# One 512-column matmul call in place of four 128-column calls in column groups, for the pair sums of layer 0

## The chip, the cores and the metric

The kernel runs on one NeuronCore of one Trainium2 chip. The metric is the device time of one execution in microseconds (us), the median of several runs. Five engines matter: TensorE (PE, with its weight loads shown apart as PEld), VectorE (DVE), ScalarE (ACT), GpSimd (POOL) and SyncE (SP), which only issues DMAs here.

## The reference, cut to what matters

A recommender tower: 2048 rows, 16 embedding lookups of 256 elements each, three layers of pairwise interaction, and a three-layer perceptron on top.

```python
e = jnp.stack([tbl_0[ids[:, 0]], ..., tbl_15[ids[:, 15]]], axis=1)      # (2048, 16, 256)
xk = x = e
for i in range(3):
    z = jnp.einsum('bfe,bge->bfge', x, xk).reshape(B_, 256, E_)         # all pairs f, g
    z = jnp.einsum('bcl,oc->bol', jnp.swapaxes(...), Ws[i]) + bs[i]     # 256 pairs -> 16 outputs
    z = jnp.sum(jax.nn.relu(z), axis=-1)                                # sum over the 256 elements
    xk = jnp.broadcast_to(z[:, :, None], (B_, 16, 256))
h = jnp.concatenate([z0, z1, z2, dense_ctx], axis=1)                    # 48 + 16 features
y = relu(relu(h @ W_top1 + b_top1) @ W_top2 + b_top2) @ W_top3
```

As the kernel does it, the roles are turned: the 256 elements are what PE contracts over in `w0_sb`, pairs of fields lie along the free axis, and layer 0's sum runs over pairs (f, g). The change is in that last sum alone.

## The kernel before

The 2048 rows are 16 blocks of 128 rows, and one loop of 17 frames handles them as a pipeline: frame b does most of block b, the end of blocks b-1 and b-2, and the start of block b+1. Each engine has its program written out by hand in a fixed order, and semaphores join them; nothing is scheduled by a tool. The same loop stands once for PE, once for ACT and once for DVE; POOL has a loop of its own.

For a block, POOL gathers embedding rows by indirect DMA (16 gathers of 128 rows) and forms products inside a quarter of the fields (`intra`, called i0 and i1 after the half it serves). PE transposes the rows into `t_ps` (tiles named by quarter and half, as tile (2,0)); ACT copies them to `xt`. DVE multiplies quarters with each other into `prod` (units u0 to u5), ACT squares `xt` into `sq`. PE contracts each of these parts with `w0_sb` (`contract`): eight calls of 512 (for `intra` 384) columns, in four column groups of 32 output partitions, into one bank of `z_ps`. Two parts share a bank, so a block has five banks, k = 0 to 4: (u0,u1), (u2,sq), (i0,i1), (u3,u4), (u5).

For each bank ACT applies bias and relu (`rectify`, into `relu0`), and then PE sums over pairs (`sum_pairs`, the place of the change): a bank of 128 partitions x 512 holds 4 column groups x 2 units x 16 outputs along partitions and 4 pairs x 128 rows along the free axis. A selection matrix `sel0_sb` adds the partitions up, and all five banks accumulate into `zs_ps`. The third bank has 384 columns. When the fifth is in, ACT copies the sums to `zs_sb` (`move_zs`), PE adds the parts that are left and turns rows onto partitions (`fold_z0`), and ACT copies layer 0's 16 outputs to `z_all` (`move_z0`). Only then can DVE form layer 1's products for this block (`outer`).

The order around the change, in frame b:

```python
# PE:  ... transpose_tile(b, 2, 1), sum_pairs(b - 1, 4), fold_z0(b - 1), transpose_tile(b, 3, 0),
#          contract(b, "u0"), form_feat(b - 2), contract(b, "u1"), mlp_in(frame, "mlp_a"),
#          sum_pairs(b, 0), contract(b, "i0"), ...
#          contract(b, "i1"), sum_pairs(b, 1), contract(b, "u3"), sum_pairs(b, 2),
#          contract(b, "u4"), transpose_tile(b + 1, 1, 1), sum_pairs(b, 3)
# ACT: ... copy_tile(b, 2, 1), move_zs(b - 1), sum_outer (4 rows), move_z0(b - 1),
#          copy_tile(b, 3, 0), move_feat(b - 2), rectify(b, 0), mlp_in(frame, "mlp_a"),
#          sum_outer (12 rows), copy_tile(b, 3, 1), ...
```

From frame 5 on, steps of the perceptron for the blocks before stand in between (`mlp_in`). Its last step leaves a row of 512 results in `y_row`, which SP stores.

Of the kernel before, what the change touches and what calls it, by code (L numbers as in the profile page):

```python
# [12 lines left out]
P = 128  # L13
NF = 16
# [5 lines left out]
GROUPS = 4  # L20
# [23 lines left out]
def build(nc, tables, ids, w0t, w12t, bias0, bias12, dense, w1, b1, w2, b2, w3,  # L44
# [9 lines left out]
    with ExitStack() as ctx:  # L54
# [15 lines left out]
        zs_sb = sb("zs_sb", [P, P])  # L70
# [6 lines left out]
        y_row = sb("y_row", [1, MC])  # L77
# [8 lines left out]
        fold_sb = sb("fold_sb", [P, NF])  # L86
# [91 lines left out]
        def _(sp):  # L178
# [14 lines left out]
            for t in range(NT):  # L193
                sp.wait_ge(turn_moved, mlp_turn(t, MLP_STEPS - 1) + 1)
                sp.dma_start(y_out[:, t * MC:(t + 1) * MC], y_row[:, :]).then_inc(stored, 16)
# [102 lines left out]
        def _(act):  # L298
# [33 lines left out]
            def move_zs(b):  # L332
                if not 0 <= b < NB:
                    return
                act.wait_ge(summed, pair_no(b, NPAIRS - 1) + 1)
                act.activation(zs_sb[:, :], zs_ps[:, 0:P], ACT.Copy).then_inc(zs_moved, 1)

            def move_z0(b):
                if not 0 <= b < NB:
                    return  # L340
                act.wait_ge(folded, b + 1)
                act.activation(z_all[:, b % 2, 0, :], zs_ps[:, P:P + NF], ACT.Copy).then_inc(z_ready, 1)
# [26 lines left out]
            def mlp_move(t, i):  # L369
                act.wait_ge(turn_ready, mlp_turn(t, i) + 1)  # L370
                if t == 0 and i == 0:
                    act.wait_ge(mlp_loaded, 16 * MLP_LOADS)
                if i < M1:
# [5 lines left out]
                else:  # L379
                    if t > 0:  # L380
                        act.wait_ge(stored, 16 * t)
                    act.activation(y_row[:, :], turn_ps[0:1, :], ACT.Copy).then_inc(turn_moved, 1)
# [47 lines left out]
        def _(pe):  # L430
# [48 lines left out]
            def sum_pairs(b, k):  # L479
# [6 lines left out]
                n = INTRA * 2 // GROUPS if k == PAIR_INTRA else GROUPS  # L486
                for c in range(n):
                    mm = pe.matmul(zs_ps[c * GR:(c + 1) * GR, 0:P], sel0_sb[:, SEL_OF_PAIR[k], :],  # L488
                                   relu0[:, m % 2, c * P:(c + 1) * P],
                                   start=(k == 0), stop=(k == NPAIRS - 1), skip_group_check=True)  # L490
                mm.then_inc(summed, 1)

            def fold_z0(b):
                if not 0 <= b < NB:
                    return
                pe.wait_ge(zs_moved, b + 1)
                pe.matmul(zs_ps[:, P:P + NF], zs_sb[:, :], fold_sb[:, :], start=True, stop=True).then_inc(folded, 1)
# [143 lines left out]
```

## Time and profile before

| | us |
|---|---|
| median of 3 runs | 780.59 (779.26 to 784.76) |
| the profiled execution | 783.77 |
| its span in the trace | 782.0 |

The profiled execution lies 3.2 us above the median, and 1.8 us of it lie outside the span. The page lists busy times and idle gaps of each engine; the trace behind it holds every instruction with its start. A frame takes about 43 us. In a row of the trace, the bracket at the end is the idle time of that engine ahead of the instruction and what ended it; "remote" means that no instruction seen by the trace ended it.

### The profile page before, as it was taken

What the parts mean: (1) busy time and instruction counts of PE and PEld (TensorE: products, weight loads), DVE (VectorE), ACT (ScalarE), POOL (GpSimd) and SP (SyncE); (2) the same over time, 40 slices, a digit from 0 to 9 for tenths busy, and PEclk for the clock granted to TensorE, in tenths of its full rate; (3) what the DMA queues carried; (4) which work ended last, traced back from release to release, by engine and by line L of the source; (5) the groups of instructions that cost most, each with busy time, mean ns of one, the idle gap of its engine ahead of it and who ended that gap; (6) DMA issues with size and microseconds to landing.
All of it is one profiled execution on the core that took longest, in us unless ns stands there. A gap on an engine that the chain in (4) does not pass through costs nothing.

```text
span 782.0 us, 10339 instructions
## 1 busy us (share of the span) xinstructions
PE 539.8 (69%) x3904; PEld 196.5 (25%) x3904; DVE 575.3 (74%) x262; ACT 463.5 (59%) x1357; POOL 457.4 (58%) x351
## 2 busy tenths in 40 slices
PE   2404867585767867678877678678867778788427
PEld 1101322232222222223222222223222223232102
DVE  1704996969788796978798887969796878888220
ACT  1003376747485676866575856767675747767751
POOL 6772575747677575756577776757675763333000
PEclk9956979889898989899998989899989778899757
DMA  5331011111111111211111121111111110000000
GB/s 136 99 106 42 14 55 41 55 55 54 55 47 56 32 57 32 58 48 55 55 55 55 41 57 36 57 30 54 52 55 55 55 55 1 1 1 1 0 0 0
DMA packets 14185, 35.39 MB, mean 45 GB/s; under 512 B 5348, under 2 KB 5732, under 8 KB 14120
## 3 DMA queue, kind: packets, MB, share of 16 engines
q0 software_dynamic: 12288, 33.57, 15.0%
q1 hardware_dynamic: 1848, 1.17, 0.6%
q8 instruction: 31, 0.51, 0.3%
q14 instruction: 18, 0.15, 0.1%
HBM read 34.71 MB, written 0.01 MB: 44 GB/s over the span
## 4 chain that ended last, share of the span: by engine, by line
PE 38%; ACT 33%; issue 10%; DVE 9%; another core or an unknown queue 8%; POOL 2%; DMA 1%; ACTq 0%; DVEq 0%
PE z_ps L473 22%; ACT outer L358 21%; DVE prod L245 7%; PE turn_ps L506 6%; ACT xt L310 4%; ACT sq L318 4%; PE t_ps L444 3%; ACT relu L329 2%; DVE outer L268 2%; POOL x_rows L205 2%; PE turn_ps L539 2%; PE turn_ps L535 2%; PE zs_ps L488 2%; PE turn_ps L543 1%
## 5 line engine op out<-in xcount | busy, mean ns | idle before, releaser
L245 DVE TENSOR_TENSOR prod<-t_ps,xt 128x2048 f32<-128x2048 f32 x192 | 430.3, 2284 | 158.3 <-ACT xt L310 84.0
L217 POOL TENSOR_TENSOR intra<-xt 128x1536 f32<-128x1536 f32 (+2 forms) x90 | 211.2, 2377 | 171.2 <-ACT xt L310 168.9
L205 POOL DMA_INDIRECT x_rows<-in_tbl,ids_u x256 | 245.6, 959 | 85.0 <-issue 71.4
L358 ACT ACTIVATE outer<-outer,bias_sb 128x256 f32<-128x256 f32 x512 | 252.2, 496 | 2.4 <-DVE outer L268 2.4
L473 PE MATMUL z_ps<-prod,w_sb 128*32 128x512 f32 x1536 | 225.3, 665 | 22.5 <-DVE prod L245 19.9
L329 ACT ACTIVATE relu<-z_ps,bias_sb 128x512 f32<-128x512 f32 (+1 forms) x80 | 53.1, 664 | 174.1 <-remote 85.2
L444 PE MATMUL t_ps<-ident,x_rows 128*128 128x128 f32 x512 | 96.5, 319 | 85.4 <-ACT xt L310 49.8
L268 DVE TENSOR_TENSOR outer<-y_ps,z_all 128x2048 f32<-128x2048 f32 x64 | 143.4, 2282 | 15.5 <-ACT outer L358 8.4
L310 ACT ACTIVATE xt<-t_ps 128x512 f32<-128x512 f32 x128 | 75.0, 586 | 52.1 <-PE t_ps L444 19.4
L444 PEld LDWEIGHTS t_ps<-ident,x_rows 128*128 128x128 f32 x512 | 65.3, 162 | 145.0 <-issue 105.6
L488 PE MATMUL zs_ps<-relu,sel_sb 128*32 128x128 f32 x608 | 34.7, 285 | 96.0 <-ACT relu L329 70.5
L358 ACT ACTIVATION_READ_ACCUMULATOR outer<-outer,bias_sb 128x1 f32 x512 | 97.2, 190 | 0.0
L473 PEld LDWEIGHTS z_ps<-prod,w_sb 128*32 128x32 f32 x1536 | 53.0, 117 | 116.2 <-issue 109.0
L318 ACT ACTIVATE sq<-xt 128x2048 f32<-128x2048 f32 x32 | 61.0, 1906 | 0.0
L506 PE MATMUL turn_ps<-xt,w_sb 128*32 128x512 f32 x256 | 51.4, 946 | 3.8 <-ACT h L377 3.8
L473 PE MATMUL z_ps<-intra,w_sb 128*32 128x384 f32 x512 | 48.7, 498 | 0.0
L488 PEld LDWEIGHTS zs_ps<-relu,sel_sb 128*32 128x32 f32 x608 | 14.3, 108 | 135.6 <-ACT relu L329 92.9
L473 PE MATMUL z_ps<-sq,w_sb 128*32 128x512 f32 x256 | 34.6, 663 | 0.0
L539 PE MATMUL turn_ps<-h,w_sb 128*128 128x512 f32 x64 | 31.2, 632 | 1.6 <-ACT h L377 0.8
L348 ACT ACTIVATE yt_sb<-turn_ps 128x512 f32<-128x512 f32 x16 | 9.6, 597 | 28.0 <-PE turn_ps L506 28.0
L535 PE MATMUL turn_ps<-feat,w_sb 64*128 64x512 f32 x32 | 22.0, 774 | 2.7 <-ACT h L374 2.3
L473 PEld LDWEIGHTS z_ps<-intra,w_sb 128*32 128x32 f32 x512 | 16.7, 112 | 22.5 <-issue 22.1
(25 smaller groups left out, 123.3 us busy)
## 6 DMA issues: line engine op xcount, KB each, us to landing
x_rows<-in_tbl,ids_u POOLq DMA_INDIRECT x256
w_sb<-in_w SPq DMA_DIRECT2D x1, 512.0 KB
ids_sb<-in_ids SPq DMA_DIRECT2D x1, 128.0 KB, 2.1
feat<-in_dense SPq DMA_DIRECT2D x1, 128.0 KB
w_sb<-in_w SPq DMA_DIRECT2D x1, 128.0 KB
ident<-in_identity SPq DMA_DIRECT2D x1, 64.0 KB, 1.9
w_sb<-in_w0t SPq DMA_DIRECT2D x1, 64.0 KB
out_y<-y_row SPq DMA_DIRECT2D x4, 2.0 KB
```

Source lines behind the costliest of these rows:

```text
L205: pool.indirect_dma_start(out=x_rows[:, par, f, :], out_offset=None, in_=tables[f], in_offset=bass.IndirectOffsetOnAxis(ap=ids_u[:, NF * b ...
L217: pool.tensor_tensor(intra[:, pair, :, :, at:at + n], x[:, :, :, 0:n], x[:, :, :, d * P:d * P + n], ALU.mult).then_inc(intra_done, 1)
L245: dve.tensor_tensor(prod[:, m % PROD_RING, half, :].rearrange("p (f g s) -> p f g s", f=QF, g=QF), t_ps[:, TBANK[q, half], :, :].unsqueeze ...
L268: dve.tensor_tensor(outer[:, k, :, :].rearrange("p o (f g) -> p o f g", f=NF), y.unsqueeze(3).to_broadcast([P, OP, NF, NF]), z_all[:, b % ...
L310: act.activation(xt[:, b % 2, half, q * QF:(q + 1) * QF, :], t_ps[:, TBANK[q, half], :, :], ACT.Copy).then_inc(copied, 1)
L318: act.activation(sq[:, half, :], xt[:, b % 2, half, :, :].rearrange("p f s -> p (f s)"), ACT.Square).then_inc(squared, 1)
L329: act.activation(relu0[:, m % 2, 0:n], z_ps[:, m % 2, 0:n], ACT.Relu, bias=bias0_sb[:, :]).then_inc(rectified, 1)
L358: act.activation(outer[:, k, i, :], outer[:, k, i, :], ACT.Relu, bias=bias12_sb[:, layer - 1, o:o + 1], accum_out=z_all[:, b % 2, layer, o ...
L444: mm = pe.transpose(t_ps[:, TBANK[q, half], i, :], x_rows[:, par, q * QF + i, half * P:(half + 1) * P], ident[:, :])
L473: mm = pe.matmul(z_ps[j * GR:(j + 1) * GR, m % 2, 0:n], w0_sb[:, half, slot, :], src[:, half, j * n:(j + 1) * n], start=(slot == 0 and hal ...
L488: mm = pe.matmul(zs_ps[c * GR:(c + 1) * GR, 0:P], sel0_sb[:, SEL_OF_PAIR[k], :], relu0[:, m % 2, c * P:(c + 1) * P], start=(k == 0), stop= ...
L506: mm = pe.matmul(turn_ps[c * GR:(c + 1) * GR, :], w12_sb[:, half, :], xt[:, b % 2, half, c * QF:(c + 1) * QF, :], start=(half == 0), stop= ...
```

## The change

Each `sum_pairs` becomes one call over the whole bank: 32 output partitions, 512 columns (384 for the third bank), in the first column group alone. The four pairs that lie along the free axis are then no longer added by PE's accumulation into separate groups of partitions, but stay side by side: `zs_ps` holds 16 x 512 sums in place of 128 x 128. So `move_zs` copies 16 x 512, and `fold_z0` becomes four calls that accumulate, each with 128 of these columns as weights. `fold_sb` is a 16 x 16 identity. `y_row` is gone: the perceptron's result goes into the first row of `h1`, and the wait for the store of the group before moves from the last perceptron step to the first.

```diff
-        zs_sb = sb("zs_sb", [P, P])
+        zs_sb = sb("zs_sb", [NF, GROUPS, P])
...
-        y_row = sb("y_row", [1, MC])
...
-        fold_sb = sb("fold_sb", [P, NF])
+        fold_sb = sb("fold_sb", [NF, NF])
...
-                sp.dma_start(y_out[:, t * MC:(t + 1) * MC], y_row[:, :]).then_inc(stored, 16)
+                sp.dma_start(y_out[:, t * MC:(t + 1) * MC], h1[0:1, 0, :]).then_inc(stored, 16)
...
-                act.activation(zs_sb[:, :], zs_ps[:, 0:P], ACT.Copy).then_inc(zs_moved, 1)
+                act.activation(zs_sb[:, :, :].rearrange("p c s -> p (c s)"), zs_ps[0:NF, :],
+                               ACT.Copy).then_inc(zs_moved, 1)
...
-                act.activation(z_all[:, b % 2, 0, :], zs_ps[:, P:P + NF], ACT.Copy).then_inc(z_ready, 1)
+                act.activation(z_all[:, b % 2, 0, :], zs_ps[:, 0:NF], ACT.Copy).then_inc(z_ready, 1)
...
+                if i == 0 and t > 0:
+                    act.wait_ge(stored, 16 * t)
...
-                    if t > 0:
-                        act.wait_ge(stored, 16 * t)
-                    act.activation(y_row[:, :], turn_ps[0:1, :], ACT.Copy).then_inc(turn_moved, 1)
+                    act.activation(h1[0:1, 0, :], turn_ps[0:1, :], ACT.Copy).then_inc(turn_moved, 1)
...
-                n = INTRA * 2 // GROUPS if k == PAIR_INTRA else GROUPS
-                for c in range(n):
-                    mm = pe.matmul(zs_ps[c * GR:(c + 1) * GR, 0:P], sel0_sb[:, SEL_OF_PAIR[k], :],
-                                   relu0[:, m % 2, c * P:(c + 1) * P],
-                                   start=(k == 0), stop=(k == NPAIRS - 1), skip_group_check=True)
-                mm.then_inc(summed, 1)
+                n = INTRA * 2 // GROUPS * P if k == PAIR_INTRA else BANK
+                pe.matmul(zs_ps[0:GR, 0:n], sel0_sb[:, SEL_OF_PAIR[k], :], relu0[:, m % 2, 0:n],
+                          start=(k == 0), stop=(k == NPAIRS - 1), skip_group_check=True).then_inc(summed, 1)
...
-                pe.matmul(zs_ps[:, P:P + NF], zs_sb[:, :], fold_sb[:, :], start=True, stop=True).then_inc(folded, 1)
+                for c in range(GROUPS):
+                    mm = pe.matmul(zs_ps[:, 0:NF], zs_sb[:, c, :], fold_sb[:, :],
+                                   start=(c == 0), stop=(c == GROUPS - 1))
+                mm.then_inc(folded, 1)
```

No instruction changes its place; calls become fewer or more where they stand. At the end of a block on PE, between the transposes of tile (2,1) and those of tile (3,0), there stands before:

```order
L488 MATMUL zs_ps<-relu,sel_sb 32x128 [waits rectified]
L488 MATMUL zs_ps<-relu,sel_sb 32x128 x3
L497 MATMUL zs_ps<-fold_sb,zs_sb 128x16 [waits zs_moved]
L444 MATMUL t_ps<-ident,x_rows 128x128 [waits multiplied,copied,gathered13]
L444 MATMUL t_ps<-ident,x_rows 128x128 x3
```

And now, at the same place:

```order
L487 MATMUL zs_ps<-relu,sel_sb 32x512 [waits rectified]
L495 MATMUL zs_ps<-fold_sb,zs_sb 128x16 [waits zs_moved]
L495 MATMUL zs_ps<-fold_sb,zs_sb 128x16 x3
L444 MATMUL t_ps<-ident,x_rows 128x128 [waits multiplied,copied,gathered13]
L444 MATMUL t_ps<-ident,x_rows 128x128 x3
```

Four calls of 128 columns have become one of 512, and one fold four, all ahead of the transposes. Over the whole program PE has 2250 calls before and 2074 now.

## Rows read from the trace of the kernel before

**Rows 1.** The page: busy times; the chain that ended last, by engine

```profile
PE 539.8 (69%) x3904; PEld 196.5 (25%) x3904; DVE 575.3 (74%) x262; ACT 463.5 (59%) x1357; POOL 457.4 (58%) x351
...
PE 38%; ACT 33%; issue 10%; DVE 9%; another core or an unknown queue 8%; POOL 2%; DMA 1%; ACTq 0%; DVEq 0%
```

**Rows 2.** Groups by line and shape: busy us, mean ns, idle before

```profile
L336 ACT ACTIVATE zs_sb<-zs_ps 128x128 f32<-128x128 f32 x16 | 4.4, 277 | 1.4 <-PE zs_ps L488 0.5
...
L382 ACT ACTIVATE y_row<-turn_ps 1x512 f32<-1x512 f32 x4 | 2.3, 587 | 7.6 <-PE turn_ps L543 7.6
```

**Rows 3.** PE in order of time, frame 6: start us, us, what

```profile
306.61 0.43 PE L488 MATMUL zs_ps<-relu,sel_sb 128*32 128x128 f32 x8 [1.58 <-ACT relu L329]
307.44 0.40 PE L497 MATMUL zs_ps<-fold_sb,zs_sb 128*128 128x16 f32 x2 [0.40 <-ACT zs_sb L336]
307.68 0.63 PE L444 MATMUL t_ps<-ident,x_rows 128*128 128x128 f32 x4
308.24 1.92 PE L473 MATMUL z_ps<-prod,w_sb 128*32 128x512 f32 x16
...
310.56 1.92 PE L473 MATMUL z_ps<-prod,w_sb 128*32 128x512 f32 x16 [0.17 <-DVE prod L245]
```

**Rows 4.** ACT in order of time, the same frame

```profile
302.95 0.58 ACT L310 ACTIVATE xt<-t_ps 128x512 f32<-128x512 f32 x1
...
307.11 0.28 ACT L336 ACTIVATE zs_sb<-zs_ps 128x128 f32<-128x128 f32 x1
...
312.55 0.69 ACT L329 ACTIVATE relu<-z_ps,bias_sb 128x512 f32<-128x512 f32 x1 [1.86 <-PE z_ps L473]
313.58 0.69 ACT L374 ACTIVATE h<-turn_ps,b_sb 128x512 f32<-128x512 f32 x1 [0.34 <-PE turn_ps L535]
```

**Rows 5.** PE, the last matmuls of the program: four records, 512 columns, one output column

```profile
777.92 1.88 PE L543 MATMUL turn_ps<-h,w_sb 128*1 128x512 f32 x4 [0.78 <-ACT h L377]
```

**Rows 6.** ACT's copy of tile (3,1), in frames 2, 5, 6, 8 and 12

```profile
148.50 0.60 ACT L310 ACTIVATE xt<-t_ps 128x512 f32<-128x512 f32 x1 [3.02 <-remote]
...
279.32 0.60 ACT L310 ACTIVATE xt<-t_ps 128x512 f32<-128x512 f32 x1 [0.80 <-PE t_ps L444]
...
322.17 0.60 ACT L310 ACTIVATE xt<-t_ps 128x512 f32<-128x512 f32 x1 [2.00 <-remote]
...
409.00 0.60 ACT L310 ACTIVATE xt<-t_ps 128x512 f32<-128x512 f32 x1 [0.29 <-PE t_ps L444]
...
579.04 0.60 ACT L310 ACTIVATE xt<-t_ps 128x512 f32<-128x512 f32 x1 [1.51 <-remote]
```

**Rows 7.** ACT earlier in frame 2, and POOL's last gather ahead of 322.17

```profile
129.31 0.58 ACT L310 ACTIVATE xt<-t_ps 128x512 f32<-128x512 f32 x1
...
138.90 0.69 ACT L329 ACTIVATE relu<-z_ps,bias_sb 128x512 f32<-128x512 f32 x1 [1.86 <-PE z_ps L473]
...
319.61 0.95 POOL L205 DMA_INDIRECT x_rows<-in_tbl,ids_u  x1 [0.30 <-issue]
```

**Rows 8.** Third and fourth bank: PE in frame 6, ACT in frames 5, 6 and 14

```profile
339.14 0.42 PE L488 MATMUL zs_ps<-relu,sel_sb 128*32 128x128 f32 x6 [2.75 <-issue]
339.38 1.54 PE L473 MATMUL z_ps<-prod,w_sb 128*32 128x512 f32 x7
...
300.40 0.69 ACT L329 ACTIVATE relu<-z_ps,bias_sb 128x512 f32<-128x512 f32 x1 [0.83 <-PE z_ps L473]
...
338.51 0.58 ACT L329 ACTIVATE relu<-z_ps,bias_sb 128x384 f32<-128x384 f32 x1 [4.31 <-remote]
342.82 0.69 ACT L329 ACTIVATE relu<-z_ps,bias_sb 128x512 f32<-128x512 f32 x1 [1.77 <-PE z_ps L473]
...
681.04 0.58 ACT L329 ACTIVATE relu<-z_ps,bias_sb 128x384 f32<-128x384 f32 x1 [0.60 <-PE z_ps L473]
```

**Rows 9.** PE's contraction of u0 in frame 5

```profile
265.25 3.34 PE L473 MATMUL z_ps<-prod,w_sb 128*32 128x512 f32 x16
```

**Rows 10.** Stretches: us, busy (x) of PE, PEld, DVE, ACT, POOL; granted clock, DMA share, GB/s

```profile
266.00:268.00 2.00, 2.00 (x15) 0.22 (x5) 2.00 (x2) 0.90 (x4) 1.84 (x3) 0.50 0.00 0
```

More of the change, by code:

```diff
@@ L607 @@
     sel0 = np.zeros((GROUPS, 2, NF, 3, GR), np.float32)
-    fold = np.zeros((GROUPS, 2, NF, NF), np.float32)
     for u in range(2):
@@ L614 @@
         sel0[:, 1, o, 1, o] = 1.0
-        fold[:, 0, o, o] = 1.0
     arrays = {f"tbl_{f}": a[f"tbl_{f}"] for f in range(NF)}
@@ L630 @@
         "sel0": sel0.reshape(P, 3, GR),
-        "fold": fold.reshape(P, NF),
+        "fold": np.eye(NF, dtype=np.float32),
     }
```

## The prediction

> **What bounds the kernel now.** I read the busy times first: no engine is busy for more than 74% of the span, and the chain that ended last passes through all of them, PE 38% and ACT 33% [rows 1]. So the kernel is bound by a loop of waits between engines, and a longer step costs only where that loop runs through it. The timelines of each engine, frame by frame, show the loop.
>
> At a block's end PE runs the fifth pair sum, waits for ACT's copy, folds, transposes tile (3,0) and contracts u0 and u1, with at most 0.17 us of waiting for DVE ahead of u1 [rows 3]. ACT's first relu of the frame waits for u1 (1.86 us) and ACT's next twelve sums come behind it [rows 4]. So a delay at the block's end reaches that relu nearly whole.
>
> Whether it reaches the frame's end is decided at ACT's copy of tile (3,1). In ten frames ACT waits there, though the transposes it needs were long done [rows 6]. The copy starts a fixed time after the copy of tile (1,1), which is what starts POOL's products and gathers: 302.95 to 322.17 and 129.31 to 148.50 are both 19.2 us, and 1.6 us separate it from the end of POOL's last gather (319.61 + 0.95) [rows 4, 6, 7]. It doesn't move with ACT's own work: where a perceptron step puts 1.0 us more on ACT behind the relu [rows 4], the wait is 2.00 and not 3.02 [rows 6]. The profile doesn't say what holds ACT ("remote"), but that it keeps step with the gathers is plain. A second hold of this kind stands at the third bank's relu, 4.31 us long in frame 6 and gone (0.60) in frame 14, when POOL has no gathers left [rows 8].
>
> **What a pair sum costs.** A record of 512 columns takes its place in PE for 0.43 us, though it has one output column only: four records take 1.88 from first start to last end, so with an end latency of 0.59 (1.88 less three steps of 0.43) two take 0.43 + 0.59 = 1.02 [rows 5]. A call of `sum_pairs` is two records now. Before, its eight records share PE four at a time and end after 0.43 [rows 3]. So the result comes 0.59 later. As for the work behind it on PE: six records held it for 0.24 (339.14 to 339.38) [rows 8], and eight cost the same; two whole records hold it for 0.86, and 0.64 where the bank has 384 columns. That is 0.62 more, and 0.40 more for the third bank.
>
> **Which of the five sums show.** The first (behind the relu at 312.55) and the fourth are hidden: behind them come transposes that ACT collects later, the (3,1) ones among them, and PE has 1.58 us of idle time ahead of the fifth [rows 3]. The second is hidden in frames with the hold at the third bank's relu: PE idles 2.75 us there before the third sum [rows 8], against 0.62. Cover gone, it costs 0.62: so in frames 14 and 15. The third has no cover, since u4 and ACT's fourth relu wait behind it. That relu waits 1.77 in frame 6, where PE pauses inside u4, and 0.83 in frame 5 without a pause [rows 8]; six frames are like the one and seven like the other. I count 0.40 in those six, nothing in the seven with a pause, which is longer than 0.40, and 0.62 + 0.40 in frames 14 and 15 (no hold there): 2.4 + 2.0 = 4.4 us. If the pauses cover nothing it is 7 x 0.40 = 2.8 more.
>
> **The block's end.** The fifth sum gives 0.59. `move_zs` goes from 0.28 [rows 4] to a copy 512 wide, nearest the `y_row` copy of 0.587, also of few partitions [rows 2]: 0.31 more. The fold has two records now and eight then, each with its own load of 128 weights; transposes have such loads too, and four take 0.63, so a step is some 0.11 ((0.63 - 0.29)/3, with the latency left when the fold's 0.40 is taken as one step and an end) [rows 3]: six steps are 0.66. Bounds for the fold are 0 (all weight loads hidden) and 1.3 (at half clock); I take 0.66 since its neighbours run so. Together 1.56 us, or 1.39 where u1 waited 0.17 for DVE.
>
> The Trainium skill (TensorEngine Tiling (Array Packing), Key Properties) says that a change of tiling mode drains TensorE; a fold from 16 partitions would add one such change. In this trace the change from the transposes (128 wide) to u0 (32 wide) shows none: the transposes end at 308.31 and u0 starts at 308.24 [rows 3]. By the rule, taking 0.29 for a drain, the sum below would be some 2.6 us more.
>
> Now the cover, frame by frame. The wait at tile (3,1) is 2.4 to 3.1 in frames 1 to 4, of which one stands, about 2.0 in frames 6 and 9, 1.51 in 12: there 1.56 or 1.39 is hidden whole. It is about 0.8 in frames 5 and 10 and 0.29 in 8 [rows 6]: 0.8 + 0.8 + 1.3 = 2.9 us show. Frames 7, 11, 13, 14 and 15 have no wait: 4 x 1.56 + 1.39 = 7.6. In 13 and 14 the fold already runs at the lower clock: 1.3 more. In the last frame the four ACT sums ahead of `move_z0` hide the fold, and 0.9 shows. Sum 12.7 us.
>
> **The rest** costs nothing. The wait for the store now stands ahead of the first perceptron step of a group; the store was issued some 20 us (tail) to 40 us earlier. If that cover were gone, ACT's whole queue would stand behind it. The smaller `fold_sb` load and the shared `h1` row change no step.
>
> **Sum.** 4.4 + 12.7 = 17.1 us on the profiled 783.77, so 800.9; that run lies 3.2 above the median of 780.59, which becomes **797.7**. The forecast with its own bounds (fold, u4's pauses) is 790 to 806.
>
> **Rivals.**
>
> *All of it shows.* If the holds at tile (3,1) move with ACT instead of with the gathers, the block's end costs about 1.5 in 15 frames (22.5) plus 0.9 and 1.3, and the third sum 0.40 in thirteen frames plus 2.0: 32 us, **812**. Against it stands the 2.00 in place of 3.02.
>
> *Not slower: PE's clock stays up.* In seven frames u0 takes about 3.3 instead of 1.92 us [rows 3, 9], and the granted clock there is 0.50, the 1.2 GHz level [rows 10]; ahead of it PE was idle for some 1.6 and 0.40 around the fifth sum, as in frame 6 [rows 3], where u0 took 1.92. With longer sums and fold, PE has more work in these very gaps. If the clock then held in all seven, 7 x 1.4 = 9.9 us come back, and the 1.3 for slow folds: 17.1 - 11.2 leaves +5.9, **786.5**, within 1%. It decides from six of the seven on. That frame 6 has the same gaps and full clock shows that the gaps alone don't set it; and the copy between sum and fold makes one gap longer. The Trainium skill (TensorE: Matmul & The Clock Gate, Part 1) says that sustained activity releases the throttle, which speaks for this rival.
>
> *PE's pauses in u4 change.* PE has 2250 calls before and 2074 after, and the pauses fall where some sequence on PE runs dry, in seven frames. Were they gone, the fourth relu would wait 0.83 instead of 1.77 [rows 8]: about 0.94 x 7 = 6.6 us back, **791**. They could as well fall elsewhere: 805 or so. With the clock's gain as well it would be 780, and a little faster than now if a pause of several us goes.
>
> **How the numbers follow.** 1% is 7.8 us, about what a measurement of this kernel can tell from no change. Chances: forecast 0.55 (above 788.4 for nearly all of its range), all shows 0.15, clock up 0.12, pauses gone 0.12 (791 is above 788.4), clock and pauses together 0.06, of which 0.04 end faster by over 1%. So slower 0.82, same 0.14, faster 0.04. The range for 8 in 10 reaches from the clock rival to the case in which all shows: 786 to 812.
>
> **What would show it.** In the changed trace a `sum_pairs` call should take 1.0 us with two records; `move_zs` 0.59; the fold some 1.05 with eight records; u0 should start 1.5 us later behind the fifth relu than now, with no wait for DVE ahead of u1; the waits at tile (3,1) should shrink by 1.4 to 1.6 and vanish where they were smaller; the 19.2 us from tile (1,1) to tile (3,1) should stay in frames 1 to 4, 6, 9 and 12. I am wrong if the 19.2 us grow there (all shows), if u0 takes 1.9 in nearly all frames (clock), or if one record of 512 columns in one column group takes less than 0.43.

## The result, and the profile after

The changed kernel takes 788.68 us (median of 10 runs) against 780.45 us (median of 10 runs of the kernel before beside it). The ratio is 1.0114, with a 95% interval of 1.0072 to 1.0157: **slower by 1.1%, some 8.9 us**. (This ratio and those further on are taken over the executions within 1.5% of the shortest of their kernel, so they differ a little from quotients of the medians, here 1.0105.) The forecast said slower by 17.1 us. The profiled run of the changed kernel took 787.93 us with a span of 786.1, only 4.1 us over the span before: the traced run of the kernel before was 3.2 us above its median, so what the two traces show side by side adds up to 4.1 us, not to 8.9.

First the page of the changed kernel: busy times, and the chain that ended last.

```profile
PE 563.9 (72%) x3552; PEld 202.3 (26%) x3552; DVE 575.7 (73%) x262; ACT 468.3 (60%) x1357; POOL 456.4 (58%) x351
...
PE 42%; ACT 31%; DVE 10%; another core or an unknown queue 9%; issue 7%; POOL 1%; DMA 1%; ACTq 0%
```

PE is busy 24 us longer than in [rows 1] with 352 records fewer, and has a larger share of the chain. Its mean granted clock rose from 0.863 to 0.891.

Next the block's end on PE in frame 6, the answer to [rows 3].

```profile
305.15 1.04 PE L487 MATMUL zs_ps<-relu,sel_sb 128*32 128x512 f32 x2 [0.95 <-ACT relu L328]
306.87 1.06 PE L495 MATMUL zs_ps<-fold_sb,zs_sb 16*128 16x16 f32 x8 [0.68 <-ACT zs_sb L335]
307.86 0.66 PE L444 MATMUL t_ps<-ident,x_rows 128*128 128x128 f32 x4
308.45 1.92 PE L473 MATMUL z_ps<-prod,w_sb 128*32 128x512 f32 x16
...
310.53 1.92 PE L473 MATMUL z_ps<-prod,w_sb 128*32 128x512 f32 x16
```

The sum takes 1.04 us instead of 0.43, the fold 1.06 instead of 0.40, and u1 no longer waits for DVE. The idle time ahead of the sum went from 1.58 to 0.95, since the longer fourth sum fills it; that ahead of the fold went from 0.40 to 0.68.

ACT in the same frame, the answer to [rows 4], with its copy of tile (3,1), the answer to the 322.17 of [rows 6], and its third and fourth relus, the answer to [rows 8].

```profile
301.50 0.57 ACT L309 ACTIVATE xt<-t_ps 128x512 f32<-128x512 f32 x1
...
306.23 0.59 ACT L335 ACTIVATE zs_sb<-zs_ps 16x512 f32<-16x512 f32 x1 [0.66 <-PE zs_ps L487]
...
312.52 0.69 ACT L328 ACTIVATE relu<-z_ps,bias_sb 128x512 f32<-128x512 f32 x1 [1.61 <-PE z_ps L473]
...
320.79 0.60 ACT L309 ACTIVATE xt<-t_ps 128x512 f32<-128x512 f32 x1 [0.67 <-PE t_ps L444]
...
336.43 0.58 ACT L328 ACTIVATE relu<-z_ps,bias_sb 128x384 f32<-128x384 f32 x1 [3.62 <-issue]
...
340.31 0.69 ACT L328 ACTIVATE relu<-z_ps,bias_sb 128x512 f32<-128x512 f32 x1 [1.33 <-PE z_ps L473]
```

From the copy of tile (1,1) to the first relu it is 11.02 us (312.52 - 301.50) against 9.60 (312.55 - 302.95): 1.42 more. From that copy to tile (3,1) it is 19.29, as before the 19.22; the wait there fell from 2.00 to 0.67. So the 1.4 us are there, and here the wait at tile (3,1) swallows them. At the third and fourth relus ACT waits 3.62 and 1.33, where it was 4.31 and 1.77 [rows 8].

Where the wait was too short or u0 slow, they show. Three more of these copies, in frames 2, 3 and 7:

```profile
150.08 0.60 ACT L309 ACTIVATE xt<-t_ps 128x512 f32<-128x512 f32 x1 [1.63 <-PE t_ps L444]
...
193.47 0.58 ACT L309 ACTIVATE xt<-t_ps 128x512 f32<-128x512 f32 x1
...
365.63 0.58 ACT L309 ACTIVATE xt<-t_ps 128x512 f32<-128x512 f32 x1
```

In frame 2 the wait of 3.02 became 1.63, 1.39 less. In frames 3 and 7 nothing is left of it.

I set the two traces beside each other by stretches that begin and end at ACT's copies and relus, summed over frames 1 to 15 (us, from the start times of these rows):

| stretch | before | after | change | forecast |
|---|---|---|---|---|
| start of the program to copy (1,1) of frame 1 | 86.41 | 89.18 | +2.77 | 0 |
| copy (1,1) to the copy of tile (3,1) | 294.27 | 303.68 | +9.41 | +11.8 |
| copy of tile (3,1) to the second relu | 177.70 | 172.44 | -5.26 | 0 |
| second relu to the fourth (over the third bank) | 129.59 | 124.80 | -4.79 | +4.4 |
| fourth relu to the next copy (1,1) | 35.71 | 35.72 | +0.01 | 0 |
| last fourth relu to the end | 58.32 | 60.28 | +1.96 | +0.9 |

The loss up to tile (3,1) came about much as forecast; 10 us of gains in two stretches were not in the forecast at all. Split at the third bank's relu, the way from the second relu to the third goes from 68.1 to 61.9 us, and from there to the fourth from 61.5 to 63.0, of which 2.1 are in frames 14 and 15. So the gain behind the second relu is all in the hold at the third bank's relu, which the prediction took as given.

Groups of PE's instructions by line (busy us, mean ns of one, idle time before them) of the kernel before show what is better there:

```profile
L473 PE MATMUL z_ps<-prod,w_sb 128*32 128x512 f32 x1536 | 225.3, 665 | 22.5 <-DVE prod L245 19.9 <-issue 2.0
L506 PE MATMUL turn_ps<-xt,w_sb 128*32 128x512 f32 x256 | 51.4, 946 | 3.8 <-ACT h L377 3.8
L488 PE MATMUL zs_ps<-relu,sel_sb 128*32 128x128 f32 x608 | 34.7, 285 | 96.0 <-ACT relu L329 70.5 <-issue 25.5
```

The same groups of the changed kernel:

```profile
L473 PE MATMUL z_ps<-prod,w_sb 128*32 128x512 f32 x1536 | 219.1, 629 | 14.5 <-DVE prod L244 12.4 <-issue 2.1
L487 PE MATMUL zs_ps<-relu,sel_sb 128*32 128x512 f32 (+1 forms) x160 | 81.5, 592 | 85.4 <-ACT relu L328 64.5 <-issue 20.4 <-DVE prod L244 0.5
L506 PE MATMUL turn_ps<-xt,w_sb 128*32 128x512 f32 x256 | 49.1, 909 | 3.2 <-ACT h L379 3.2
```

Contractions and `form_yt`, which the change leaves alone, run 4 to 5% faster a record (629 for 665, 909 for 946). And the waits ahead of the sums that the profile puts down to nothing ("issue") fell from 25.5 to 20.4 us. They are no pauses of PE's own: in all eleven of the kernel before the sum starts 0.05 us behind the end of one of ACT's relus, in ten of them the third bank's, as in frame 6 (338.51 + 0.58 = 339.09, and the sum at 339.14 [rows 8]). They are the hold at the third bank's relu once more, seen from PE.

So there were two theories for the shortfall to tell apart. **The clock**: longer sums fill PE's idle stretches, and the clock rises. **The calls**: PE has 176 matmul calls fewer, and waits and pauses get shorter. The third question was whether the wait at tile (3,1) covers the block's end at all as the prediction said.

### The profile page after: what moved, and what is told of

Same layout as the page of the kernel before. It is cut to its first block, busy times and chain, and to the rows that moved or that the text cites. A ratio compares the mean times of both kernels' runs of the same rounds, so it can differ in the third digit from the quotient of the medians.

```text
span 786.1 us, 9635 instructions
## 1 busy us (share of the span) xinstructions
PE 563.9 (72%) x3552; PEld 202.3 (26%) x3552; DVE 575.7 (73%) x262; ACT 468.3 (60%) x1357; POOL 456.4 (58%) x351
## 4 chain that ended last, share of the span: by engine, by line
PE 42%; ACT 31%; DVE 10%; another core or an unknown queue 9%; issue 7%; POOL 1%; DMA 1%; ACTq 0%
PE z_ps L473 21%; ACT outer L358 19%; DVE prod L244 6%; PE turn_ps L506 6%; PE zs_ps L487 5%; PE t_ps L444 4%; ACT xt L309 4%; ACT sq L317 4%; DVE outer L267 3%; ACT relu L328 3%; PE turn_ps L539 2%; PE turn_ps L535 1%; PE zs_ps L495 1%; POOL x_rows L204 1%
## 5 line engine op out<-in xcount | busy, mean ns | idle before, releaser
L473 PE MATMUL z_ps<-prod,w_sb 128*32 128x512 f32 x1536 | 219.1, 629 | 14.5 <-DVE prod L244 12.4
L267 DVE TENSOR_TENSOR outer<-y_ps,z_all 128x2048 f32<-128x2048 f32 x64 | 143.4, 2282 | 18.5 <-ACT z_all L342 10.3
L487 PE MATMUL zs_ps<-relu,sel_sb 128*32 128x512 f32 (+1 forms) x160 | 81.5, 592 | 85.4 <-ACT relu L328 64.5
L444 PEld LDWEIGHTS t_ps<-ident,x_rows 128*128 128x128 f32 x512 | 62.5, 156 | 143.3 <-issue 92.2
L309 ACT ACTIVATE xt<-t_ps 128x512 f32<-128x512 f32 x128 | 74.7, 583 | 40.1 <-PE t_ps L444 19.6
L473 PE MATMUL z_ps<-intra,w_sb 128*32 128x384 f32 x512 | 61.3, 500 | 0.0
L506 PE MATMUL turn_ps<-xt,w_sb 128*32 128x512 f32 x256 | 49.1, 909 | 3.2 <-ACT h L379 3.2
L487 PEld LDWEIGHTS zs_ps<-relu,sel_sb 128*32 128x32 f32 x160 | 12.5, 108 | 127.2 <-ACT relu L328 84.4
L473 PE MATMUL z_ps<-sq,w_sb 128*32 128x512 f32 x256 | 33.0, 636 | 0.0
L495 PE MATMUL zs_ps<-fold_sb,zs_sb 16*128 16x16 f32 x128 | 17.3, 263 | 10.8 <-ACT zs_sb L335 10.8
```

Of the source, the lines that this page charges most:

```text
L267: dve.tensor_tensor(outer[:, k, :, :].rearrange("p o (f g) -> p o f g", f=NF), y.unsqueeze(3).to_broadcast([P, OP, NF, NF]), z_all[:, b % ...
L309: act.activation(xt[:, b % 2, half, q * QF:(q + 1) * QF, :], t_ps[:, TBANK[q, half], :, :], ACT.Copy).then_inc(copied, 1)
L444: mm = pe.transpose(t_ps[:, TBANK[q, half], i, :], x_rows[:, par, q * QF + i, half * P:(half + 1) * P], ident[:, :])
L473: mm = pe.matmul(z_ps[j * GR:(j + 1) * GR, m % 2, 0:n], w0_sb[:, half, slot, :], src[:, half, j * n:(j + 1) * n], start=(slot == 0 and hal ...
L487: pe.matmul(zs_ps[0:GR, 0:n], sel0_sb[:, SEL_OF_PAIR[k], :], relu0[:, m % 2, 0:n], start=(k == 0), stop=(k == NPAIRS - 1), skip_group_chec ...
L506: mm = pe.matmul(turn_ps[c * GR:(c + 1) * GR, :], w12_sb[:, half, :], xt[:, b % 2, half, c * QF:(c + 1) * QF, :], start=(half == 0), stop= ...
```

## The experiments

A ratio stands to the kernel before, with its 95% interval. Microseconds behind it are the ratio less one, times 780.

### The four calls back, in one column group

```diff
-                pe.matmul(zs_ps[0:GR, 0:n], sel0_sb[:, SEL_OF_PAIR[k], :], relu0[:, m % 2, 0:n], ...
+                for c in range(n):
+                    mm = pe.matmul(zs_ps[0:GR, c * P:(c + 1) * P], sel0_sb[:, SEL_OF_PAIR[k], :],
+                                   relu0[:, m % 2, c * P:(c + 1) * P], ...
```

> The changed kernel, but each pair sum is four calls of 128 columns again, all of them in column group 0: the same columns one after the other, as many matmul calls as before the change. The question is what bears the change's time: columns that no longer run four groups at a time, or the number of calls. Theory A (a column costs PE its time wherever it stands, the calls themselves cost little): as the changed kernel, 1.007 to 1.016 of the kernel before, and a fifth sum of about 1.0 us. Theory B (the changed kernel came out cheaper than forecast because PE has 176 calls fewer to run through): the sums cost their 0.6 us each and the calls as before on top, 1.018 to 1.03, and the third-bank waits of ACT are as long as before the change.

Measured: 807.82 us, **1.0306** [1.0256, 1.0355]. PE at the block's end in frame 7:

```profile
357.57 1.06 PE L488 MATMUL zs_ps<-relu,sel_sb 128*32 128x128 f32 x8 [0.94 <-ACT relu L328]
359.31 1.06 PE L498 MATMUL zs_ps<-fold_sb,zs_sb 16*128 16x16 f32 x8 [0.68 <-ACT zs_sb L335]
```

ACT's relus of the second, third and fourth banks in frame 9 of this version:

```profile
473.32 0.69 ACT L328 ACTIVATE relu<-z_ps,bias_sb 128x512 f32<-128x512 f32 x1 [1.36 <-PE z_ps L473]
478.32 0.58 ACT L328 ACTIVATE relu<-z_ps,bias_sb 128x384 f32<-128x384 f32 x1 [4.31 <-remote]
482.64 0.69 ACT L328 ACTIVATE relu<-z_ps,bias_sb 128x512 f32<-128x512 f32 x1 [1.78 <-PE z_ps L473]
```

The same three in frame 9 of the changed kernel:

```profile
461.41 0.69 ACT L328 ACTIVATE relu<-z_ps,bias_sb 128x512 f32<-128x512 f32 x1 [1.15 <-PE z_ps L473]
466.43 0.58 ACT L328 ACTIVATE relu<-z_ps,bias_sb 128x384 f32<-128x384 f32 x1 [4.33 <-remote]
469.90 0.69 ACT L328 ACTIVATE relu<-z_ps,bias_sb 128x512 f32<-128x512 f32 x1 [0.92 <-PE z_ps L473]
```

Theory B, a little above its range: the sum and the fold take the same time as in the changed kernel (1.06 each, for 1.04 and 1.06), so the columns cost what they cost, and yet 224 more calls make the program 1.9% slower, some 15 us. Little of that is direct time of the sums. In frame 9 the fourth relu waits 1.78, and 0.92 in the changed kernel. Over frames 1 to 15 the way from the second relu to the third is 68.9 us, as before the change (68.1), where the changed kernel has 61.9; from there to the fourth it is 64.0 (63.0). So the hold at the third bank's relu is as long again as before, which theory B said. From tile (1,1) to tile (3,1) it is 8.5 us more than in the changed kernel, from there to the second relu 7.2 more, and u0 takes over 3 us in seven frames, as before the change, and not in four (`form_yt` runs at 982 ns a record). **Fewer calls are a gain that the change brings along**, in these two traces in that hold and in the clock. A call brings its weight loads with it; the two were not run apart. The prediction had the calls as the rival on PE's pauses, at a chance of 0.12, but priced it at the fourth relu, and inside u4.

### The block's end alone

```diff
+                if k == NPAIRS - 1:
+                    for c in range(GROUPS):
+                        pe.matmul(zs_ps[c * GR:(c + 1) * GR, P:BANK], sel0_sb[:, 0, :],
+                                  relu0[:, m % 2, P:BANK], start=False, ...)
...
-                act.activation(zs_sb[:, :], zs_ps[:, 0:P], ACT.Copy).then_inc(zs_moved, 1)
+                act.activation(zs_sb[:, :], zs_ps[:, :], ACT.Copy).then_inc(zs_moved, 1)
...
+                for _ in range(GROUPS):
+                    mm = pe.matmul(zs_ps[:, P:P + NF], zs_sb[:, 0:P], fold_sb[:, :], ...)
```

`y_row` is gone here too, as in the change.

> The kernel before with the costs of the block's end alone: ahead of the fifth sum's calls four calls of 384 columns more, one in each column group, that add columns nobody uses (extra work, no part of the computation); move_zs copies 128x512 in place of 128x128; the fold is run four times over. The sums 1 to 4 stay as they are. Theory A (the block's end shows as far as the hold at tile (3,1) does not cover it, and the rest of the sums is hidden): from the copy of tile (1,1) to the first relu +1.3 to 1.6 us a frame, the waits at tile (3,1) shorter by as much, and 1.006 to 1.016 of the kernel before. Theory B (most of the change's time comes from the sums of the other banks): 1.000 to 1.005. Theory C (nothing is covered, and all of it shows): 1.025 or more.

Measured: 807.39 us, **1.0292** [1.0245, 1.0340], some 23 us. The profiled run is the shortest of its runs (800.77). PE's block end in frame 7 there:

```profile
352.30 0.85 PE L487 MATMUL zs_ps<-relu,sel_sb 128*32 128x384 f32 x8 [1.57 <-ACT relu L328]
352.97 0.40 PE L491 MATMUL zs_ps<-relu,sel_sb 128*32 128x128 f32 x8
354.09 1.56 PE L501 MATMUL zs_ps<-fold_sb,zs_sb 128*128 128x16 f32 x8 [0.72 <-ACT zs_sb L335]
355.49 1.09 PE L443 MATMUL t_ps<-ident,x_rows 128*128 128x128 f32 x4
356.52 3.64 PE L472 MATMUL z_ps<-prod,w_sb 128*32 128x512 f32 x16
```

By its size this is theory C, but not by its mechanism. In frames at the full clock the first relu comes 1.38 us later (10.98 after the copy of tile (1,1), 9.60 before), and the wait at tile (3,1) takes it up: in frame 6 it is 0.78 instead of 2.00, and that copy comes 19.38 us after tile (1,1). What theory A left out is the clock: idle stretches of 1.57 and 0.72 us stand here one behind the other, and fold, transposes and u0 behind them take up to 1.9 times as long (1.56, 1.09 and 3.64 us, for 1.07, 0.63 and 1.93 in its frame 6). Seven frames have some of this, as many as have a slow u0 in the kernel before, but they lose more: it is 16.24 us to the first relu in the longest, and over all frames 21 us go beyond 10.98 each, where the kernel before has 13 beyond 9.60. **The longer block's end costs clock beside its own 1.4 us.** Which part of it does, the copy that lengthens the idle stretch ahead of the fold (0.72 for 0.40) or the longer sum and fold, was not run apart. In the changed kernel the longer fourth sum makes the first of the two stretches shorter again.

### The hidden sums alone, and one of them

Here and in the two that follow, the call behind the chosen sums is:

```diff
+                if k in (0, 1, 3):
+                    mm = pe.matmul(zs_ps[0:GR, P:BANK], sel0_sb[:, 0, :],
+                                   relu0[:, m % 2, P:BANK], start=False, ...)
```

> The kernel before with one more call of 384 columns in column group 0 behind the sums 1, 2 and 4 of each block (extra work, no part of the computation), so that these three hold PE some 0.6 us longer, as the change makes them; the block's end and the third sum stay as they are. Theory A (they are hidden, and PE's fuller stretches give back some of its clock): 0.990 to 1.002 of the kernel before. Theory B (hidden, but no effect on the clock): 1.000 to 1.004, with the time from relu to relu as before. Theory C (not hidden): 0.6 us in each of some 45 places, or 15 if only the second shows: 1.011 to 1.035.

Measured: 777.19 us, **0.9932** [0.9904, 0.9959], with the clock at 0.894 and `form_yt` at 807 ns a record: theory A. Work was added, and the program is 5 us faster. u0 runs at full clock (1.92 us) in every frame. The next run has the call behind the fourth sum only (`if k == 3`):

> The kernel before with one more call of 384 columns in column group 0 behind the fourth sum alone (extra work, no part of the computation). It lies in PE's idle stretch of 1.58 us ahead of the fifth sum and shortens it to about 0.95, as the change does with its longer fourth sum. Theory A (u0's lower clock comes from these idle stretches, and filling this one keeps the clock up): u0 1.92 us and copy (1,1) to first relu 9.6 in all frames, in place of 11 to 12.5 in seven, and 0.990 to 0.998 of the kernel before. Theory B (the gain with three such calls came from the other two, at the second and third relu): u0 slow in about as many frames as now, 0.998 to 1.003.

Measured: 772.70 us, **0.9913** [0.9875, 0.9952]; again A. Frame 7 of the kernel before, where u0 is slow, has these rows on PE:

```profile
349.03 0.42 PE L488 MATMUL zs_ps<-relu,sel_sb 128*32 128x128 f32 x8 [1.58 <-ACT relu L329]
349.85 0.40 PE L497 MATMUL zs_ps<-fold_sb,zs_sb 128*128 128x16 f32 x2 [0.40 <-ACT zs_sb L336]
...
350.66 3.41 PE L473 MATMUL z_ps<-prod,w_sb 128*32 128x512 f32 x16
```

And frame 7 with one more call behind the fourth sum:

```profile
347.56 0.43 PE L488 MATMUL zs_ps<-relu,sel_sb 128*32 128x128 f32 x8 [0.95 <-ACT relu L329]
348.38 0.40 PE L500 MATMUL zs_ps<-fold_sb,zs_sb 128*128 128x16 f32 x2 [0.40 <-ACT zs_sb L336]
...
349.19 1.92 PE L473 MATMUL z_ps<-prod,w_sb 128*32 128x512 f32 x16
```

The sum, the fold and u0 are the same instructions. What differs ahead of them is the added call, and with it the idle time ahead of the sum, 0.95 instead of 1.58; u0 takes 1.92 instead of 3.41, and the granted clock is 1.00 over it (349.20 to 351.10), the 2.4 GHz level, instead of 0.54 (350.70 to 354.00), most of it at 1.2 GHz. All fifteen frames take 9.59 to 10.04 us to the first relu; before, seven take 10.95 to 12.45. From tile (3,1) to the second relu it is 166.2 us in all, 11.5 less than before. (The profiled run is the shortest of its twelve, 768.25.) The rule on which the prediction's clock rival drew, that sustained activity releases the throttle (the Trainium skill, TensorE: Matmul & The Clock Gate, Part 1), agrees with these rows.

### The third sum alone

```diff
-                if k in (0, 1, 3):
+                if k == 2:
```

> The kernel before with one more call of 384 columns in column group 0 behind the third sum alone (extra work, no part of the computation): the third sum's term of the change by itself. Theory A (what shows without gathers, some 1.07 us a frame at the fourth relu, is mostly taken up by the hold at the third bank's relu): 0.998 to 1.006. Theory B (it shows in all frames as it does without gathers): 15 x 1.0 us, 1.015 to 1.022.

Measured: 782.91 us, **1.0033** [0.9995, 1.0070]: theory A, some 2.6 us, and not clear of nothing. The added call is more than the change gives the third sum: in frames 14 and 15, which have no hold, the fourth relu waits 1.97 here and 1.33 before, 0.64 more, where the prediction has 0.40 for the third sum and 0.62 for the second. The 1.07 us at the fourth relu that the expectation names are the second and third sums together (0.62 + 0.40).

Added up, the three parts give 22.8 - 5.3 + 2.6 = 20.1 us, near the 23.9 of the version with four calls; all of these add calls. The changed kernel takes calls away, and is at 8.9.

### Without the gathers

```diff
-                    if b + 2 < NB:
-                        gather(b + 2, 2 * pair)
-                        gather(b + 2, 2 * pair + 1)
...
-                    pe.wait_ge(gathered[par][q], GATHER * (b // 2 + 1))
+                    pe.wait_ge(gathered[par][q], GATHER)
```

> The kernel before without the gathers of blocks 2 to 15 (left out: those blocks compute on the rows of blocks 0 and 1). POOL has its products only. Theory A (the waits at tile (3,1) and at the third bank's relu are held by POOL's gathers): both waits are gone or under 1 us in all frames, and the time is 0.92 to 0.97 of the kernel before. Theory B (they belong to POOL's products or to something else): both waits stay within 0.5 us, 0.99 to 1.01.

> The changed kernel without the gathers of blocks 2 to 15, to be set against the kernel before without them. Theory A (the holds cover a part of the block's end; without them all of it shows): 22 to 32 us slower than that kernel. Theory B (the cover isn't theirs): 6 to 12 us slower, as with the gathers. Theory C (what decides is TensorE's clock, which falls in pauses; without holds there are fewer): under 15 us slower, with u0 at full clock in nearly all frames of both kernels.

Measured: 681.75 us (0.8681 [0.8643, 0.8718] of the kernel before, and below theory A's range) and 735.88 us, so **54 us** lie between them, where with gathers it is 8.9. ACT in frame 3 of the kernel before, without gathers: the copies of tiles (1,1) and (3,1), and the relus of the second, third and fourth banks.

```profile
145.24 0.58 ACT L307 ACTIVATE xt<-t_ps 128x512 f32<-128x512 f32 x1
...
161.32 0.57 ACT L307 ACTIVATE xt<-t_ps 128x512 f32<-128x512 f32 x1
...
174.78 0.69 ACT L326 ACTIVATE relu<-z_ps,bias_sb 128x512 f32<-128x512 f32 x1 [1.12 <-PE z_ps L470]
176.07 0.58 ACT L326 ACTIVATE relu<-z_ps,bias_sb 128x384 f32<-128x384 f32 x1 [0.60 <-PE z_ps L470]
179.94 0.69 ACT L326 ACTIVATE relu<-z_ps,bias_sb 128x512 f32<-128x512 f32 x1 [1.33 <-PE z_ps L470]
```

The last three of these in the changed kernel without gathers:

```profile
178.90 0.69 ACT L325 ACTIVATE relu<-z_ps,bias_sb 128x512 f32<-128x512 f32 x1 [1.12 <-PE z_ps L470]
180.19 0.58 ACT L325 ACTIVATE relu<-z_ps,bias_sb 128x384 f32<-128x384 f32 x1 [0.60 <-PE z_ps L470]
185.12 0.69 ACT L325 ACTIVATE relu<-z_ps,bias_sb 128x512 f32<-128x512 f32 x1 [2.40 <-PE z_ps L470]
```

Both holds are gone: no frame has a wait at tile (3,1), which comes 16.08 us after (1,1) here and not 19.2, and it is 0.60 at the third bank's relu in every frame. PE's waits ahead of the third sum are gone with it, as its group of sums without gathers shows:

```profile
L485 PE MATMUL zs_ps<-relu,sel_sb 128*32 128x128 f32 x608 | 34.1, 282 | 45.3 <-ACT relu L326 45.3
```

So the holds belong to the gathers, as the prediction read from their step with them, and more than the two holds goes with them (13% of the time). The traces also keep the times at which counts (semaphores) rise, and these say what ACT is held by. In frame 6 of the kernel before, with gathers, the count that the copy of tile (3,1) waits for rises at 322.15, 4.3 us after PE's last transpose of that tile ends in its row (317.25 + 0.63), and the copy starts at 322.17; the count for the third relu rises at 338.48, 4.0 us after the contraction of i1 ends at 334.45. Without gathers, in frame 3, both rise within 0.05 us of the end of PE's work. So by PE's rows the work is done in time, and the count of it reaches ACT late.

What the change costs without gathers is theory A, but above its 22 to 32: to the first relu 30.0 us (15 x 1.43 = 21.5, and u0 at the lower clock in most frames of the changed kernel), at the fourth relu 16.0 (15 x 1.07: 2.40 - 1.33 in the rows), and 6.6 between tile (3,1) and the second relu. The holds hide most of this in the real kernel, the 1.07 of the second and third sums more than any other term, and no stretch shows a gain from the calls saved where there are no holds.

### Less of it: two column groups

```diff
+                for c in range(2):
+                    w = min(2, n - 2 * c) * P
+                    mm = pe.matmul(zs_ps[c * GR:(c + 1) * GR, 0:w], sel0_sb[:, SEL_OF_PAIR[k], :],
+                                   relu0[:, m % 2, 2 * c * P:2 * c * P + w], ...
...
```

> A middle dose: each sum as two calls of 256 columns in two column groups, the fold as two calls from 64 partitions. Four records in two groups take two steps of a 256-column record where the change takes two of a 512-column one, so the fifth sum should take about 0.59 + 0.22 = 0.8 us as seen from its own row (0.43 before, 1.0 after), the fold 0.1 to 0.3 more than before, the copy 0.1 more: some 0.6 us at the block's end in place of 1.4. Theory A (size of the block's end decides, first behind the cover at tile (3,1)): 1.000 to 1.005 of the kernel before, most of the frames with a wait at tile (3,1) unchanged in length. Theory B (leaving the four column groups costs by itself, whatever the columns): 1.008 to 1.015.

Measured: 777.21 us, **0.9860** [0.9806, 0.9914], below what either theory gave. It scatters more than any other (766.4 to 790.8 us, with the profiled run the longest, and 0.993 as a ratio of medians), so whether and by how much it is faster stays uncertain, and its trace cannot show why. It saves 256 of the 352 records that the change saves, and pays a quarter of the block's end: to the first relu 9.97 us at full clock, 0.37 more than before.

### Another order at the block's end

```diff
-                sum_pairs(b - 1, 4)
-                fold_z0(b - 1)
                 transpose_tile(b, 3, 0)
                 contract(b, "u0")
+                sum_pairs(b - 1, 4)
                 form_feat(b - 2)
+                fold_z0(b - 1)
                 contract(b, "u1")
```

ACT's order follows it (`sum_outer`, `move_zs`, `copy_tile(b, 3, 0)`, `move_feat`, `move_z0`).

> The changed kernel with another order at the block's end: PE transposes tile (3,0) and contracts u0 first, then runs the fifth sum, the projection's step and the fold, and then u1; ACT copies tile (3,0) ahead of move_zs. The copy between sum and fold then lies beside u0 instead of in a gap ahead of it. Theory A (the change's time is the 1.4 us of the block's end on the way to the first relu, and the lower clock that its gap brings in u0): copy (1,1) to first relu 1 us or more shorter than in the changed kernel, u0 at full clock in more frames, and 0.985 to 1.003 of the kernel before. Theory B (the path to the first relu runs over something else, and the order is worth nothing): 1.007 to 1.016, as the changed kernel. Theory C (u1 now waits behind the fold for move_zs, and the feature and perceptron steps start late): 1.02 or more.

> The same new order in the kernel before, with its four calls in four column groups. There the fifth sum, the copy and the fold stand on the way to the first relu with 0.43 + 0.28 + 0.40 us and two hand-overs between engines. Theory A (they are on the path, and the gap lowers the clock of u0): the first relu comes 1 us earlier in frames without a hold, u0 is at full clock in more than the eight frames of now, and 0.980 to 0.998. Theory B (the hold at tile (3,1) takes all of it): 0.997 to 1.003. Theory C (late features): 1.01 or more.

Measured: the changed kernel with this order 783.83 us, **0.9973** [0.9943, 1.0003]; the kernel before with it 778.88 us, **0.9906** [0.9872, 0.9939]. Theory A for both in time. In the first, the first relu comes 10.03 us after tile (1,1) where the changed kernel had 11.02 (frames without other delays), and u0 is at full clock in all fifteen frames, for eleven in the changed kernel. In the second it does not come earlier at all: 9.6 us in all frames. There u1 waits 0.94 us for DVE (at 356.18, frame 7), so the path ran over DVE; the gain is the clock of u0 alone, which is full in fifteen frames instead of eight. That half of A missed.

### Together

> The kernel before with both edits that came out faster: the new order at the block's end, and the three more calls of 384 columns (extra work, no part of the computation) behind the sums 1, 2 and 4. Theory A (both act through u0's clock, which either alone already keeps up in all frames): no more than the better of the two, 0.986 to 0.995. Theory B (they add): 0.976 to 0.986.

> Sums as two calls of 256 columns in two column groups, with the new order at the block's end. With two groups alone u0 ran slow in four frames of the profiled run, and the runs scattered by 3%. Theory A (the block's end off the path, and the longer hidden sums fill PE's gaps): u0 at full clock in nearly all frames, 0.978 to 0.990 of the kernel before with a smaller scatter. Theory B (the two edits act through the same clock and hold): 0.988 to 0.997, as either alone.

The new order with the three added calls: 776.43 us, 0.9983 [0.9949, 1.0017], above what either theory gave. The two do not add, and together are no better than either alone. Both act through u0's clock, which either keeps up; what took the rest wasn't separated. The new order with two column groups: 760.13 us, **0.9737** [0.9682, 0.9792], **the best of all, 2.6% faster than the kernel before** and below theory A's range. PE at the block's end in its frame 5:

```profile
257.03 0.63 PE L444 MATMUL t_ps<-ident,x_rows 128*128 128x128 f32 x4 [0.77 <-ACT xt L310]
257.58 1.92 PE L473 MATMUL z_ps<-prod,w_sb 128*32 128x512 f32 x16
259.33 0.60 PE L489 MATMUL zs_ps<-relu,sel_sb 128*32 128x256 f32 x4
260.18 0.27 PE L531 MATMUL turn_ps<-ident,z_all 128*48 128x128 f32 x1 [0.25 <-ACT outer L358]
260.40 0.61 PE L499 MATMUL zs_ps<-fold_sb,zs_sb 64*128 64x16 f32 x4
261.58 1.92 PE L473 MATMUL z_ps<-prod,w_sb 128*32 128x512 f32 x16 [0.56 <-DVE prod L245]
```

The longer sum and fold lie beside ACT's copies now and ahead of a u1 that waits for DVE anyway, so the block's end is free. Thirteen frames take 9.6 us to the first relu, as at full clock before. That alone is not the 2.6%: the kernel before with the new order also takes 9.6 us, and is at 0.9906. What else differs in the two traces is the hold at tile (3,1): that copy comes 17.8 to 18.5 us after tile (1,1) in eight frames here, and 19.3 in the same frames there. So the hold is not set by the gathers alone; why it is shorter here was not tested.

## Why the prediction came out as it did

The direction was right, with the block's end as its main term and nearly every duration. The size was twice too large: two gains were put at nothing or left to rivals, and the term for the second and third sums was too large. The measured 788.7 lies just below the forecast's own bounds of 790 to 806 and inside the range of 786 to 812.

- **Durations.** Sum 1.04 us (forecast 1.0), `move_zs` 0.59 (0.59), fold 1.06 (1.05), first relu 1.42 later (1.39 to 1.56), u1 without a wait for DVE: as foreseen. No gap for a change of tiling mode shows between the fold and the transposes: the fold ends at 307.93 and they start at 307.86, so the rule on such changes that the prediction weighed (the Trainium skill, TensorEngine Tiling (Array Packing), Key Properties) shows no time here either.
- **The cover at tile (3,1).** Mostly as foreseen: the 19.2 to 19.35 us stay in frames 1, 2, 4, 5, 6, 9 and 13, the waits shrink by 1.2 to 1.4 us in frames 1, 2, 4, 6 and 9, and without gathers they are gone. Frames 3 and 12, which the prediction also named, grow to 21.3 and 19.6 us; in frame 3 u0 takes 3.46 us. The stretch as a whole is +9.4 us where 11.8 was forecast.
- **The step that failed first: "The first and fourth are hidden"**, so counted at zero. Hidden they are, but the longer fourth sum shortens PE's idle time ahead of the fifth to 0.95 us, and a call like that alone is worth 7 us in the kernel before, with u0 at full clock in all frames. The prediction saw that PE has more work in these gaps, but counted that as a rival which decides only if u0 is full in six of seven frames. In the changed kernel u0 is slow (3.42 to 3.64 us) in four frames, 3, 7, 10 and 15, in place of seven. Up to the first relu nothing came back for that (22.6 us more over the fifteen frames, 1.5 a frame). What came back, came as faster records in `form_yt` and the contractions: -5.3 us ahead of the second relu. That the longer copy ahead of the fold (idle 0.68 for 0.40) takes clock away again in those four frames would fit, but is not shown.
- **The second: the hold at the third bank's relu was taken as given.** It got shorter, 6.3 us over all frames from the second relu to the third, and with the calls put back this is gone. So -4.8 us were measured between the second and fourth relu in place of +4.4. The rival "PE's pauses in u4 change", at 0.12, named the fewer calls, but its price, 0.94 at the fourth relu in seven frames, is not what happened: the fourth relu's waits in frames 1 to 13 add up to 20.7 us before and 20.0 after.
- **The second and third sums (4.4 us)** were over-sized. Where there is no hold, in frames 14 and 15 and without gathers, they show as foreseen (1.07 for 1.02 us at the fourth relu). Of the 0.40 in six other frames nothing can be told apart from the shorter hold.
- **Left out:** +2.8 us at the start, where block 0's sums have no cover, and 1.1 us more at the end than the 0.9.

The clock's rival came half true, and that on the calls in its cause and not in its place; the measured 788.7 lies between the forecast of 797.7 and the 780 for both together. The forecast treated mainly as alternatives what were terms of one sum. That it kept its direction is in part luck: the gains that it left out, 10 us, could have been larger than the loss.

**What stays open.** What delays the counts of PE's work while POOL gathers, and how fewer calls shorten the hold at the third bank's relu: the changed kernel with the new order has as few, and takes 134.7 us from the second to the fourth relu, for 124.8 without the new order and 129.6 before the change. Instructions that engines fetch behind the gathers' transfers do not explain it: the page of the kernel before lists 31 such transfers in its larger queue of them, as many as without gathers (28 after, 32 with four calls), and of the 22 waits of over 0.5 us at tile (3,1) and at the third relu in its frames 1 to 13, 19 see no transfer of instructions at all. That gathers and holds go together is shown; which part of a gather does it was not run apart.

## What to carry to other kernels

Fewer and longer calls on TensorE are two changes in one: columns that run one after the other where they ran side by side cost what a longer row of the trace says, and the calls saved gave time back here where another engine was held waiting for this one. Ask of each stretch that a longer step fills whether the clock of the step behind it was full; where it was not, hidden work can be a gain, as here. And where a wait for another engine stands between two short steps, move independent work into that gap before making the steps cheaper: here that took the longer sums of two column groups off the path, though not wholly those of one (10.03 us to the first relu, for 9.6).

## What was not expected of the hardware

- Added, unused work made a program faster: one more call of 384 columns a block, 0.9913 of the time, with u0 at 1.92 us instead of 3.41 in frame 7.
- With the sums' columns and order the same, four calls for one cost 1.9% of the program, though the fifth sum takes 1.06 us one way and 1.04 the other.
- POOL's gathers hold engines that do not use their data: in the ten frames of the kernel before in which ACT waits at tile (3,1), the count rises 3.5 to 4.5 us after PE's transposes end; without gathers, 0.01 us after (frame 3).
